# Entry of the second attention: two fused operations, no barriers, and the first sequence's root and norm placed earlier

### Which function is being tuned?

```python
    # inside _L0_ffn_ref
    return _layer_norm(x + moe_out, gamma, beta)
...
    h = _L0_tok_ref(x, L0_tok_weights, L0_tok_emb_weight)
    h = h + _L0_attn_ref(_layernorm(h, axis=-1), ...)
    h = h + _L0_ffn_ref(_layernorm(h, axis=-1), ...)
    h = h + _L1_attn_ref(_layernorm(h, axis=-1), ...)
    h = h + _L1_ffn_ref(_layernorm(h, axis=-1), ...)
```

### Which lines change?

The two barriers go; the fills become part of the engines' own streams with semaphores (TensorE waits once for `minus` and `b_one`, the transfer of the maxima once for the cleared `shift`). The entry's norm, scale, shift and residual become two fused operations a tile on VectorE: `(hid - mean) * gamma`, which needs no root, and `that * rstd + z`; GpSimd adds beta to `z` instead of to `hid`, eight steps earlier. The root of the first sequence moves from step -22 to -25, ahead of the second sequence's gathers, and the first sequence's norm moves from GpSimd (steps -20 and -16) to VectorE (step -22). Later sequences keep root and norm on GpSimd. The diff, without its lines on names of semaphores and on the count that a transfer waits for:

```diff
@@ -768,14 +768,6 @@
         den_ps = ctx.enter_context(nc.psum_tensor("c_den_ps", [P, 512], F32))
         misc = ctx.enter_context(nc.psum_tensor("c_misc", [P, BANKS, 512], F32))
 
-        nc.vector.tensor_copy(b_one[CB:P, :], const["bias_rows"][CB:P, 0:1].broadcast_to([CB, SEQ]))
-        nc.vector.memset(minus[:, :].bitcast(F32), 0.0)
-        nc.gpsimd.memset(shift[:, :, :].bitcast(F32), 0.0)
-        nc.all_engine_barrier()
-        for at in (0, HALF):
-            nc.vector.memset(minus[at:at + 1, :].bitcast(F32), -1.0)
-        nc.all_engine_barrier()
-
         def side(o):
             return slice(o * HALF, (o + 1) * HALF)
 
@@ -795,7 +787,7 @@
             @block.vector
             def _(dve):
                 def partial_moments(q, ts):
-                    dve.wait_ge(s["hid_done"], q + 1)
+                    dve.wait_ge(s["hid_done"], T * q + ts.stop)
                     for t in ts:
                         nc.vector.bn_stats(stats[:, t, :], hid[:, q * T + t, :]).then_inc(s["stats_done"], 1)
 
@@ -875,25 +867,21 @@
                         dve.wait_ge(s["stats3_done"], q * T + t + 1)
                         nc.vector.bn_aggr(mv3[:, t, :], stats3[:, t, :]).then_inc(s["moments3_done"], 1)
 
-                def entry_norm(q, ts):
-                    dve.wait_ge(s["rstd3_done"], 2 * q + 2)
+                def entry_centre(q, ts):
                     dve.wait_ge(s["moments3_done"], T * (q + 1))
                     for t in ts:
                         rows = hid[:, q * T + t, :]
-                        nc.vector.tensor_scalar(rows, rows, mv3[:, t, 0:1], rstd3[:, t:t + 1],
-                                                ALU.subtract, ALU.mult).then_inc(s["normed3"], 1)
-
-                def entry_scale(q):
-                    dve.wait_ge(s["normed3"], T * (q + 1))
-                    rows = hid[:, q * T:(q + 1) * T, :]
-                    nc.vector.tensor_tensor(rows, rows, w["gamma"][:, :].unsqueeze(1).broadcast_to([P, T, DIM]),
-                                            ALU.mult).then_inc(s["scaled3"], 1)
-
-                def entry_residual(q):
+                        nc.vector.scalar_tensor_tensor(rows, rows, mv3[:, t, 0:1], w["gamma"][:, :],
+                                                       ALU.subtract, ALU.mult).then_inc(s["centred3"], 1)
+
+                def entry_finish(q, ts):
+                    dve.wait_ge(s["rstd3_done"], 2 * q + 2)
                     dve.wait_ge(s["shifted3"], q + 1)
-                    dve.wait_ge(s["entered"], 16 * (q + 1))
-                    rows = hid[:, q * T:(q + 1) * T, :]
-                    nc.vector.tensor_tensor(rows, z[:, :, :], rows, ALU.add).then_inc(s["hid_done"], 1)
+                    dve.wait_ge(s["centred3"], T * q + ts.stop)
+                    for t in ts:
+                        rows = hid[:, q * T + t, :]
+                        nc.vector.scalar_tensor_tensor(rows, rows, rstd3[:, t:t + 1], z[:, t, :],
+                                                       ALU.mult, ALU.add).then_inc(s["hid_done"], 1)
 
                 def leave_stats(q, ts):
                     wait_taken(dve, ("O", (q, ts.start // 2)))
@@ -914,6 +902,21 @@
                         nc.vector.tensor_scalar(hid[:, q * T + t, :], hid[:, q * T + t, :], mv2[:, t, 0:1],
                                                 rstd2[:, t:t + 1], ALU.subtract, ALU.mult).then_inc(s["normed2"], 1)
 
+                def first_norm():
+                    dve.wait_ge(s["rstd_done"], 2)
+                    for t in range(T):
+                        for to, channels in ((0, slice(0, DIM)), (DIM, slice(CA, DIM))):
+                            width = channels.stop - channels.start
+                            nc.vector.tensor_scalar(xn[:, t, to:to + width], hid[:, t, channels],
+                                                    mv[:, t, 0:1], rstd[:, t:t + 1], ALU.subtract, ALU.mult
+                                                    ).then_inc(s["norm_done"], 1)
+
+                nc.vector.memset(minus[:, :].bitcast(F32), 0.0).then_inc(s["minus_cleared"], 1)
+                nc.vector.tensor_copy(b_one[CB:P, :], const["bias_rows"][CB:P, 0:1].broadcast_to([CB, SEQ])
+                                      ).then_inc(s["prepared"], 1)
+                dve.wait_ge(s["minus_cleared"], 1)
+                for at in (0, HALF):
+                    nc.vector.memset(minus[at:at + 1, :].bitcast(F32), -1.0).then_inc(s["prepared"], 1)
                 for n in range(first, last):
                     if 0 <= n + AHEAD < N:
                         row_max(n + AHEAD)
@@ -929,11 +932,10 @@
                         entry_moments(q)
                     for half, shift_by in enumerate((-32, -31)):
                         if (q := seq_at(n, shift_by)) is not None:
-                            entry_norm(q, range(2 * half, 2 * half + 2))
-                    if (q := seq_at(n, -29)) is not None:
-                        entry_scale(q)
-                    if (q := seq_at(n, -27)) is not None:
-                        entry_residual(q)
+                            entry_centre(q, range(2 * half, 2 * half + 2))
+                    for half, shift_by in enumerate((-28, -27)):
+                        if (q := seq_at(n, shift_by)) is not None:
+                            entry_finish(q, range(2 * half, 2 * half + 2))
                     for half, shift_by in enumerate((-25, -24)):
                         if (q := seq_at(n, shift_by)) is not None:
                             partial_moments(q, range(2 * half, 2 * half + 2))
@@ -950,6 +952,8 @@
                         residual(q, k)
                     if (q := seq_at(n, -23)) is not None:
                         moments(q)
+                    if n == -22:
+                        first_norm()
                     for half in range(2):
                         if (q := seq_at(n, 33 + half)) is not None:
                             leave_stats(q, range(2 * half, 2 * half + 2))
@@ -1015,10 +1019,10 @@
                                             ).then_inc(s["rstd3_done"], 1)
 
                 def entry_shift(q):
-                    pool.wait_ge(s["scaled3"], q + 1)
-                    rows = hid[:, q * T:(q + 1) * T, :]
-                    nc.gpsimd.tensor_tensor(rows, rows, w["beta"][:, :].unsqueeze(1).broadcast_to([P, T, DIM]),
-                                            ALU.add).then_inc(s["shifted3"], 1)
+                    pool.wait_ge(s["entered"], 16 * (q + 1))
+                    nc.gpsimd.tensor_tensor(z[:, :, :], z[:, :, :],
+                                            w["beta"][:, :].unsqueeze(1).broadcast_to([P, T, DIM]), ALU.add
+                                            ).then_inc(s["shifted3"], 1)
 
                 def leave_root(q):
                     pool.wait_ge(s["moments2_done"], T * (q + 1))
@@ -1055,12 +1059,16 @@
                             gather(q, i)
                     if (q := seq_at(n, -34)) is not None:
                         entry_rstd(q)
-                    if (q := seq_at(n, -28)) is not None:
+                    if (q := seq_at(n, -36)) is not None:
                         entry_shift(q)
-                    if (q := seq_at(n, -22)) is not None:
+                    if n == -37:
+                        nc.gpsimd.memset(shift[:, :, :].bitcast(F32), 0.0).then_inc(s["shift_cleared"], 1)
+                    if n == -25:
+                        root(0)
+                    if (q := seq_at(n, -22)) is not None and q:
                         root(q)
                     for half, shift_by in enumerate((-20, -16)):
-                        if (q := seq_at(n, shift_by)) is not None:
+                        if (q := seq_at(n, shift_by)) is not None and q:
                             normalize(q, range(2 * half, 2 * half + 2))
                     for _, (q, half) in uses(n, "X"):
                         if half:
@@ -1164,6 +1172,8 @@
                         wait_taken(sp, ("M", u))
                         if u >= QK:
                             sp.wait_ge(s["turned_in_psum"], T * (u - QK + 1))
+                        if u == 0:
+                            sp.wait_ge(s["shift_cleared"], 1)
                         sp.dma_start(shift[0:HALF + 1:HALF, u % QK, :].bitcast(F32), maxima[:, u % 2, :].bitcast(F32)
                                      ).then_inc(s[f"max_in{u % QK}"], 16)
                     if (q := seq_at(n, 35)) is not None:
@@ -1173,6 +1183,8 @@
 
             @block.tensor
             def _(pe):
+                pe.wait_ge(s["prepared"], 3)
+
                 def fill(kind, n):
                     use = (kind, n)
                     if turn_of[use] > 1:
```

(4 more changed lines are left out.)

### Where does the old version spend its time?

How to read it: one execution, slowest core, us unless ns; L and a number is a source line. 1 busy time by engine, 2 the same in 40 slices (tenths; PEclk the granted TensorE clock), 3 DMA queues, 4 the chain that set the end, 5 groups by cost and what they waited for, 6 DMA issues and landing times. The chain is left out here.

```text
span 2161.6 us, 32172 instructions
## 1 busy us (share of the span) xinstructions
PE 1860.0 (86%) x10326; PEld 1309.8 (61%) x10326; DVE 1324.0 (61%) x3145; ACT 763.2 (35%) x1478; POOL 1050.4 (49%) x820
## 2 busy tenths in 40 slices
PE   0378898889868991999999999999996969999997
PEld 0266776666556780555555555555554857777776
DVE  3455655554267662688888888898773354444443
ACT  0034444445304330444444444454542112222222
POOL 6433333332043435667677776766552044444443
PEclk9889999999959995999999999999997569999999
DMA  3122222221402221000000000100002302222221
GB/s 104 29 45 60 60 60 60 48 53 49 147 14 78 86 81 53 21 10 23 23 16 27 12 29 10 33 13 8 9 8 97 146 17 38 38 38 38 38 38 25
DMA packets 80772, 96.29 MB, mean 45 GB/s; under 512 B 21117, under 2 KB 65570, under 8 KB 79587
## 3 DMA queue, kind: packets, MB, share of 16 engines
q1 hardware_dynamic: 58196, 63.35, 10.3%
q0 software_dynamic: 21648, 30.69, 7.0%
q10 hardware_dynamic: 768, 0.20, 0.0%
HBM read 48.05 MB, written 26.87 MB: 35 GB/s over the span
## 5 line engine op out<-in xcount | busy, mean ns | idle before, releaser
L306 DVE CUSTOM_DVE_ANT_0 a_junk<-a_scores,attn0.causal_wide 128x128 f32<-128x128 f32 (+3 forms) x384 | 181.3, 488 | 182.6 <-PE a_scores L641 181.6
L1006 POOL TENSOR_TENSOR c_sums<-c_sums,c_probs 128x1024 f32<-128x1024 f32 x96 | 229.6, 2392 | 120.5 <-ACT c_probs L1083 118.2
L1083 ACT ACTIVATE c_probs<-c_turned 128x1024 f32<-128x1024 f32 x192 | 196.9, 1026 | 226.1 <-PE c_turned L1242 226.0
L814 DVE TENSOR_REDUCE c_nmax<-c_scores 128x2 f32<-128x1024 f32 x192 | 230.7, 1202 | 63.5 <-PE c_scores L1228 61.8
L476 ACT ACTIVATE a_probs<-a_turned 128x512 f32<-128x512 f32 (+3 forms) x384 | 162.7, 441 | 209.3 <-PE a_turned L655 203.5
L1633 POOL DMA_INDIRECT out<-ffn_y,ffn_order x71 | 112.6, 1586 | 195.7 <-ACT ffn_y L1740 189.7
L1624 POOL DMA_INDIRECT ffn_x<-ffn_src,ffn_order x142 | 137.9, 971 | 120.4 <-DVE ffn_weight L1690 84.5
L840 DVE RECIPROCAL c_den<-c_den 128x128 f32<-128x128 f32 x192 | 179.4, 938 | 13.0 <-ACT c_den L1121 12.8
L1266 PE MATMUL c_y_ps<-c_probs,c_v 128*64 128x512 f32 x768 | 183.5, 598 | 0.2 <-ACT c_y L1123 0.2
L1669 DVE COPY ffn_mxTa<-ffn_mxT_ps 128x128 f32<-128x128 f32 x142 | 41.2, 290 | 212.3 <-PE ffn_mxT_ps L1761 212.3
L641 PE MATMUL a_scores<-a_k_stack,a_q_stack 97*128 97x128 f32 (+3 forms) x384 | 149.7, 396 | 13.7 <-DVE a_nmax L306 6.9
(11 more groups left out here) (293 smaller groups left out, 4424.2 us busy)
## 6 DMA issues: line engine op xcount, KB each, us to landing
ffn_y<-ffn_y SPq DMA_DIRECT2D x71, 96.0 KB
a_k_stack<-a_hi SPq DMA_DIRECT2D x48, 128.0 KB, 3.0
a_q_stack<-a_hi SPq DMA_DIRECT2D x96, 64.0 KB, 2.6
ffn_src<-hid SPq DMA_DIRECT2D x16, 384.0 KB, 3.1
ffn1.up<-in_L_up SPq DMA_DIRECT2D x1, 4608.0 KB, 28.4
a_k_stack<-a_lo SPq DMA_DIRECT2D x24, 128.0 KB, 3.1
a_q_stack<-a_lo SPq DMA_DIRECT2D x48, 64.0 KB, 2.2
ffn_acc<-hid SPq DMA_DIRECT2D x8, 384.0 KB, 2.6
```

Source lines behind the costliest of these rows:

```text
L306: nc.vector.tensor_tensor_reduce(junk[:, m % 2, 0:(q + 1) * P], rows_ps[:, m % 2, 0:(q + 1) * P], w["causal_wide"][:, (T - 1 - q) * P:T * ...
L814: nc.vector.tensor_reduce(nmax[:, u % 2, t:t + T + 1:T], rows_ps[:, :, :], AX, ALU.max).then_inc(s["max_done"], 1)
L1006: nc.gpsimd.tensor_tensor(total, before, probs[:, u % 2, j, :, :], ALU.add).then_inc(s["summed"], 1)
L1083: nc.scalar.activation(probs[:, u % 2, j, :, :], cols_ps[:, :, :], ACT.Exp, scale=D1 ** -0.5).then_inc(s["exp_done"], 1)
```

### What were the times without the change?

| what | value |
|---|---|
| median of 3 runs | 2159.05 us |
| the profiled execution | 2163.37 us, span of its trace 2161.6 us |
| TensorE matmul busy | 1860.0 us (86% of the span) |
| VectorE busy | 1324.0 us (61%) |
| ScalarE busy | 763.2 us (35%) |
| GpSimd busy | 1050.4 us (49%) |
| TensorE busy, 830 to 862 us | 0.00 of 32 us, granted clock 0.50 |
| TensorE busy, 862 to 880 us | 15.32 of 18 us, granted clock 0.73 |
| TensorE busy, 1000 to 1200 us | 196.07 of 200 us, granted clock 1.00 |
| VectorE busy, 1000 to 1200 us | 170.94 of 200 us |
| GpSimd busy, 1000 to 1200 us | 147.59 of 200 us |

### What was expected?

TensorE idles 45.7 us at the second attention's entry, then is close to always busy, so only entry and short waits count. About 11 us at the entry plus 2 us later give 13: 2159 - 13 = 2146 us, range 2137 to 2153.

### Did it help?

Faster: a run takes 0.67% less time than it did.

| | before | changed |
|---|---|---|
| median of the first comparison | 2159.49 us (2156.03 to 2161.05) | 2145.05 us (2142.32 to 2145.66) |
| ratio, 95% interval | | 0.9933 (0.9916 to 0.9950) |
| second comparison, in a later job | 2162.10 us | 2146.21 us |
| ratio, 95% interval | | 0.9926 (0.9912 to 0.9939) |
| profiled execution, span of its trace | 2163.37 us, 2161.6 us | 2142.32 us, 2140.2 us |

The kernel is 14.4 us faster in the first comparison and 15.9 us in the second. The two profiled executions lie 21.4 us apart in span, more than the medians; the changed kernel's is the fastest of its four runs. Part of the 21.4 us lies outside the second attention: its start is 1.75 us earlier in the changed trace, ahead of any changed line, and the stretch from its last scores to the end is 4.6 us shorter.

The account below looks back on a forecast made before the run.

Parts of the forecast that it names:

- Term one: Start of the second attention: without fills and barriers ahead of them, the gathers start 3.5 us earlier, at about 819.75.
- Term two: First sequence's residual chain: scale, shift and separate add go, saving about 4 us; about 1.5 us reach the second sequence's gathers.
- Term three: First sequence's norm, GpSimd to VectorE: last gather 3.5 us earlier, the part behind it 2 to 3 us shorter.
- near 855 us: Second attention's entry: the first projection starts about 11 us earlier in all, near 855 in the trace.
- Term four: Seven later entries: fused operations need some 5 us a sequence against 7; TensorE's short waits shrink by perhaps 2 us altogether.
- The way to a slower kernel: Fused operations take 1.5 us or more beside GpSimd's sums, VectorE falls behind in seven sequences; about 2167 us, slower 0.04.

### Why the prediction came out as it did

The changed kernel took 2145.05 us against 2159.49 us, and 2146 us had been forecast. The sum was right within a microsecond in part by luck: the entry was put too high (11 us forecast, 9.2 measured) and the later sequences far too low (2 us forecast, 5.5 to 7.4 measured), and the two errors offset each other.

**The main cause.** About half of the gain comes from the later sequences, and there from the place of one operation. Before the change, VectorE multiplied four tiles by gamma (2.94 us beside GpSimd's sums) in the very step in which it should also split off the low part of the next queries, and ahead of it. TensorE waited for that split (`c_q_lo`, what the rounded queries `c_q_hi` leave over) 1.2 us in each of six sequences, 7.1 us in all. The changed order has nothing long there, and these waits are gone. With this operation booked one step earlier and nothing else changed, the kernel before took 2153.02 us against 2160.34 us, 7.3 us less. With the four old operations put back into the changed kernel at their old steps, the waits came back at 7.1 us and 5.4 us of gain were left. The other part is the first projection of the stage, which starts 9.2 us earlier (40.1 instead of 49.35 us after the start of the experts' last output operation). Its largest piece is the first sequence's norm on VectorE: with root and norm both put back the projection came at 42.35 us, with the root alone put back at 37.7 us. The pipelined stretch, from the first to the last scores with keys on the partitions, is 5.5 us shorter in the pair of traces. With 0.3 us between projection and stretch, the last of these scores start 15.0 us earlier (799.9 instead of 814.9 us after the same operation), which fits the 14.4 us of the medians.

**Where the time is bounded.** The prediction said that TensorE is idle until the first sequence is ready and close to always busy afterwards, so that only the entry and short waits count. That held: those are the two places where the time came from.

**Term one, barriers, 3.5 us.** The first gather started 2.9 us earlier instead: it stands 3.56 us after the experts' last output operation begins, and the forecast had put it where the fills used to begin, at 3.0 us. With fills and barriers put back, the first projection came 2.15 us later, and the median of 2145.93 us can't be told from the changed kernel's. The fill that left the front (1.40 us) and the shift now run on GpSimd beside VectorE's last sum, which takes 1.87 us there; with the fill back in front it took 0.58 us.

**Term two, the first residual's chain, 4 us saved, of which 1.5 us reach the second sequence's gathers.** This step failed in sign. The chain from moments to moments did get shorter, from 8.1 us (836.63 to 844.69) to 4.5 us (833.36 to 837.81). But the part ahead of it, from the first gather to the moments, got 1.4 us longer, 14.8 instead of 13.4, by that slow sum. And the root ahead of the second sequence's gathers makes GpSimd wait 2.85 us for the moments and then takes 1.3 us, where before it was at work on gathers meanwhile. From the first gather of the stage to the second sequence's first one it takes 20.8 us, against 19.2 us before: 1.7 us lost, where 1.5 us were to be won. With the root alone put back behind four gathers, the first projection came 2.0 to 2.5 us earlier and the median was 2140.19 us beside 2146.21 us. So one part of the change, the root's earlier place, cost time.

**Term three, the first sequence's norm on VectorE.** The forecast was 3.5 us for the half of it between the gathers and 2 to 3 us behind the last one. From the first to the last of the second sequence's gathers it is 9.9 us instead of 16.4, which is 6.5 us less: the half norm of 3.5 us, the root of 1.4 us that moved ahead, and 1.6 us of slower gathers and waits between them. Behind the last gather it is 5.8 instead of 7.4 us, 1.5 us less. That the projection would then wait for the second sequence's gathers and statistics was right: in the trace the transposed input lies ready at 844.2 us, and VectorE reaches its low part at 853.21 us, behind a sum that waits for the last gather. So the four parts of the entry are -2.9 + 1.7 - 6.5 - 1.5 = -9.2 us, against -11 us forecast (3.5, 1.5, 3.5 and 2.5). The forecast "near 855 us" in the trace was met (855.15), but 1.75 us of that is the earlier start of the whole stage in that trace.

The Trainium skill, page "PSUM — Partial Sum Buffer", section "Engine vs sequencer instructions", says that the queues of ScalarE, VectorE and GpSimd are strictly first in, first out. The traces agree in every row used here: work that was ready stood 9 us behind a sum that was not, and 2.1 us (954.87 to 956.94 us) behind a scale operation of 2.94 us that TensorE did not need.

**Term four, the later entries, 2 us.** The direction was right and the work of VectorE was sized well (5.3 us a sequence measured, 5 forecast, 6.9 before), but the term was mis-sized: 5.5 us in the pair of traces, 7.3 us for the place of the scale operation alone. (The 2.44 us that the forecast took for the scale operation in each later sequence is the mean over all eight: the first two took 0.96 and 0.95 us, the six others 2.94 us.) It was argued from the engine's total work. What mattered was which instruction stood next in VectorE's order, and the wait for the low part of the queries, 7.1 us in six pieces, could have been read beforehand from the waits of the kernel before and followed to the scale operation in the order of time.

**The way to a slower kernel** was fused operations of 1.5 us each. Their median was 0.41 us and their means 0.56 and 0.77 us. Some did cost more, up to 2.3 us, but too few for VectorE to fall behind.

### What carries over to other kernels?

In a pipeline whose bottleneck engine waits a little in each round, follow each of these waits to the instruction just ahead of the awaited one on the other engine: moving that one by a step can give what rewriting it gives. Before moving an operation ahead of issues of transfers on the same engine, ask whether its input is ready by then; if not, everything behind it pays for its wait. When a part of an entry is taken off the path, look for what the first consumer waits for next, and count the gain only up to there.

### What did the runs show of the hardware?

In the kernel before, an operation of VectorE with two tensors in SBUF took three times as long beside a long operation of GpSimd: the multiplication of 128x768 elements took 0.96 us at the first entry, with GpSimd free, and 2.94 us beside a sum of 2.40 us. The split of the queries, which reads one tensor from PSUM and one from SBUF, took 0.69 us beside such a sum (944.15 us in the changed kernel) and without one (858.28 us). The fused operations of 192 elements took 402 ns at least and up to 2312 ns.

The Trainium skill, page "Trainium Architecture — The Big Picture", section "What this means for kernel authors", says that VectorE and GpSimd share a pair of ports under an exclusive lock. The durations agree with it: 2.94 us is nearly the sum (3.08 us) of what was left of GpSimd's operation (956.20 - 954.08 = 2.12 us) and 0.96 us.

TensorE's clock fell for a few microseconds inside the busy pipeline in five of the eight profiled executions. The stretches of the changed kernel's trace show it (busy time of each engine, then the granted clock, the share of the DMA engines and GB/s):

```profile
878.00:882.00 4.00, 3.12 (x23) 1.90 (x22) 2.25 (x7) 1.79 (x4) 1.24 (x1) 1.00 0.00 0
...
882.00:886.00 4.00, 3.32 (x15) 2.00 (x14) 1.82 (x2) 2.15 (x3) 3.77 (x4) 0.66 0.00 1
...
884.00:888.00 4.00, 4.00 (x19) 2.53 (x17) 1.23 (x1) 1.61 (x2) 3.92 (x4) 0.66 0.00 1
...
1604.00:1610.00 6.00, 4.75 (x22) 2.30 (x24) 2.96 (x4) 2.05 (x2) 5.49 (x4) 0.74 0.03 10
```

A mean of 0.66 is a mixture of its two levels, 1.2 and 2.4 GHz; ahead of the fall TensorE was busy for 3.12 of 4 us (878 to 882 us), with two short waits for ScalarE close to each other:

```profile
880.73 0.50 PE L1254 MATMUL c_turned<-c_q_hi,c_k_hi 64*128 64x512 f32 x2 [0.88 <-ACT c_probs L1091]
...
883.04 0.61 PE L1254 MATMUL c_turned<-c_q_hi,c_k_hi 64*128 64x512 f32 x2 [0.68 <-ACT c_probs L1091]
```

A second such place lies near 1604 to 1610 us, with a mean of 0.74, behind waits of 1.21 and 1.11 us. The same waits stand in the trace with fills and barriers put back (885.34 and 887.65 us, 0.88 and 0.68 us long), and there the clock stays at 1.00. Each costs up to 1.6 us, by the missing share of the clock times the stretch (0.26 x 6 us at the second), and the changed pipeline without any took 738.2 us in two traces (with fills and barriers put back, and with the first root and norm put back). That is 7.4 us under the kernel before, whose trace shows none behind 872 us either. That is why one trace's 5.5 us and the 7.1 us of vanished waits do not contradict each other. Why the clock falls behind these waits in some executions and not in others was not tried.
